# Moving one normalisation to GpSimd in a four-layer graph network, with the third stage's steps respread and written out

## The chip, the core and the metric

The kernel runs on one NeuronCore of a Trainium2 chip. The engines work side by side and each runs its own instructions in order: TensorE (PE in the profile; PEld is its weight load), VectorE (DVE), ScalarE (ACT), GpSimd (POOL) and SyncE (SP), which only issues transfers here. They wait for each other on semaphores. The metric is the device time of one execution in microseconds; the median of several runs is compared.

## What is computed

The input is `x` of 64 batches by 128 nodes by 128 features and a 128 by 128 matrix `adj`. Four layers follow each other, and each adds its graph network's output to its input and normalises over the features:

```python
x = _layernorm(x + _L0_gnn_ref(x, adj, ...))   # two batch norms around a hidden layer
x = _layernorm(x + _L1_gnn_ref(x, W, adj, bias))   # the convolution
x = _layernorm(x + _L2_gnn_ref(...))           # two mixings, then four LSTMs
x = _layernorm(x + _L3_gnn_ref(...))           # attention over 256 edges

def _layernorm(x, axis=-1, eps=1e-05):
    m = jnp.mean(x, axis=axis, keepdims=True)
    v = jnp.var(x, axis=axis, keepdims=True)
    return (x - m) / jnp.sqrt(v + eps)

def _L1_gnn_ref(x, W, adj, bias):
    adj_0 = jnp.diag(jnp.diagonal(adj)); adj_1 = jnp.triu(adj, k=1); adj_2 = jnp.tril(adj, k=-1)
    h = jnp.einsum('bjf,kfo->kbjo', x, W)
    out = einsum(adj_0, h[0]) + einsum(adj_1, h[1]) + einsum(adj_2, h[2])
    return out + bias[None, None, :]
```

## The kernel before

The program is a row of blocks, and all engines meet at the end of each. The change touches one block only, the convolution block. It takes what layer 0's network left (`OP`, kept in `XS`), ends layer 0 (second batch norm, transpose, residual, layernorm) and computes all of layer 1. It works on 16 tiles of four batches (512 columns). A tile `t` passes through these stages, each a small function of one engine:

- ACT `norm_y` (L859): batch norm of the tile into `yT`. PE `turn` (L830): four transposes into `pTr`.
- DVE `stats0` (L890, L131, L136): `z0` = `pTr` + the input tile, then mean and variance of each of the four batches. ACT `root0` (L141): square root of the variance.
- DVE `apply0` (L161, L164): reciprocal `rs`, then four instructions of 128 columns, one for each batch, that write the normalised `x1`.
- ACT `high` (L865) copies `x1` into the fp32r tile `x1_hi`; POOL `low` (L810) writes the rest, `x1_lo`; POOL `add_bias` (L815) writes `x1` + bias into `XS` as layer 1's residual.
- PE `mix` (L840 to L842): for each batch three matmuls with the split adjacency into the bank `pMx[b]`. ACT `copy_mixed` (L875): four copies to `mixed`. PE `product` (L850): 24 matmul passes into `pO`.
- DVE `stats1` (L905, L131, L136): `z1` = `pO` + `XS`, then its statistics. ACT `root1` (L141). DVE `shift1` (L147, L149): `rs` and `sh` = -mean*rs. ACT `apply1` (L155): four instructions that write the normalised tile to `XS`.

`pipeline(eng, n, stages)` sets the order on each engine. It is called once for every engine with pairs (delay, stage), and in step `u` the engine does each stage, in the order listed, for tile `u - delay`. The first steps are written out, the middle ones are a hardware loop of four steps a turn, and the last are written out again. `straight` asks for more steps to be written out. Tiles have two slots (`s = t % 2`), and waits such as `dve.wait_ge(lo_done, t - 1)` keep a slot until its last reader is done. After its 16 tiles POOL does two more small products for the next block (`dst1h`, L821), the second waiting for the first:

```python
pipeline(pool, NT, [(2, low), (2, add_bias)])
pipeline(pe, NT, [(1, turn), (3, product), (2, mix)])
pipeline(act, NT, [(2, high), (0, norm_y), (1, root0), (5, apply1), (2, copy_mixed), (4, root1)])
pipeline(dve, NT, [(1, stats0), (5, shift1), (1, apply0), (4, stats1)])
```

Of the kernel before, what the change touches and what calls it, by code (L numbers as in the profile page):

```python
# [5 lines left out]
ALU = mybir.AluOpType  # L6
ACT = mybir.ActivationFunctionType
# [30 lines left out]
def pipeline(eng, n, stages, straight=0):  # L38

    depth = max(delay for delay, _ in stages)
    peel = -(-max(depth + 1, straight) // STEPS) * STEPS

    def step(t):
        for d, stage in stages:
            if 0 <= t - d < n:
                stage(t - d, (t - d) % 2, (t - d) // 2, ((t - d) // GT, (t - d) % GT))

    for t in range(peel):  # L50
        step(t)
    with eng.Fori(peel // STEPS, n // STEPS) as turn:
        for u in range(STEPS):
            for d, stage in stages:
                stage(STEPS * turn + (u - d), (u - d) % 2, STEPS // 2 * turn + (u - d) // 2,
                      (STEPS // GT * turn + (u - d) // GT, (u - d) % GT))
    for t in range(n, n + depth):
        step(t)


def late(t):

    return not isinstance(t, int) or t >= 2
# [201 lines left out]
def adj_resnorm_kernel(nc, x, adj, W1, b1, g1, be1, W2, b2, g2, be2, W3, bias3, Wg0, bg0, Wg1, bg1,  # L265
# [5 lines left out]
    with Scope(nc) as top:  # L271
# [508 lines left out]
        with Scope(nc) as sc:  # L780
# [7 lines left out]
            z1 = sc.sb("z1", [P, 2, TB, P])  # L788
            pool_chain = sc.sem("pool_chain_c")
            n0, n1 = Norm(sc, "n0", eps[:, 0:1]), Norm(sc, "n1", eps[:, 0:1])  # L790
            pTr = [sc.ps(f"pTr{i}") for i in range(2)]
            pMx = [sc.ps(f"pMx{i}") for i in range(4)]
            pO = [sc.ps(f"pO_c{i}") for i in range(2)]
            hi_done, lo_done = sc.sem("hi_done_c"), sc.sem("lo_done_c")
            y_done, tr_done, z0_done, x1_done, xb_done, mx_done, mixed_done, prod_done, z1_done, x2_done = (
                sc.sem(n) for n in ("y_done", "tr_done", "z0_done", "x1_done", "xb_done", "mx_done", "mixed_done", "prod_done", "z1_done", "x2_done"))
            with nc.Block() as block:
                @block.sync
                def _(sp):
# [5 lines left out]

                @block.gpsimd
                def _(pool):
                    def low(t, s, j, at):
                        pool.wait_ge(hi_done, t + 1)
                        pool.tensor_tensor(x1_lo[:, s, :, :], x1[:, s, :, :], x1_hi[:, s, :, :].bitcast(F32), ALU.subtract).then_inc(lo_done, 1)  # L810

                    def add_bias(t, s, j, at):

                        pool.wait_ge(x1_done, TB * t + TB)
                        pool.tensor_tensor(XS[:, ds(t * TB, TB), :], x1[:, s, :, :],  # L815
                                           bias3_all[:, :].unsqueeze(1).broadcast_to([P, TB, P]), ALU.add).then_inc(xb_done, 1)
                    pipeline(pool, NT, [(2, low), (2, add_bias)])

                    link = Chain(pool, pool_chain)
                    for c in range(EC):  # L820
                        link(pool.tensor_tensor(dst1h[:, c, :], dst1h[:, c, :], picked_rows[:, c, :], ALU.mult))  # L821

                @block.tensor
                def _(pe):
                    def turn(t, s, j, at):
                        pe.wait_ge(y_done, t + 1)
                        if late(t):
                            pe.wait_ge(z0_done, t - 1)
                        for b in range(TB):
                            ins = pe.transpose(pTr[s][:, P * b:P * b + P], yT[:, s, P * b:P * b + P], ident[:, :])  # L830
                        ins.then_inc(tr_done, 1)

                    def mix(t, s, j, at):
                        pe.wait_ge(lo_done, t + 1)
                        for b in range(TB):
                            if late(t):
                                pe.wait_ge(mixed_done, TB * t + b - 3)
                            elif t:
                                pe.wait_ge(mixed_done, b + 1)
                            pe.matmul(pMx[b][:, 0:3 * P], x1_hi[:, s, b, :], splitT_hi[:, :, :], start=True, stop=False)  # L840
                            pe.matmul(pMx[b][:, 0:3 * P], x1_hi[:, s, b, :], splitT_lo[:, :, :], start=False, stop=False)
                            pe.matmul(pMx[b][:, 0:3 * P], x1_lo[:, s, b, :], splitT_hi[:, :, :], start=False, stop=True).then_inc(mx_done, 1)  # L842

                    def product(t, s, j, at):
                        if late(t):
                            pe.wait_ge(z1_done, t - 1)
                        for b in range(TB):
                            pe.wait_ge(mixed_done, TB * t + b + 1)
                            for k in range(3):
                                ins = pe.matmul(pO[s][:, P * b:P * b + P], mixed[:, s, k, b, :], W3s[:, k, :], start=(k == 0), stop=(k == 2))  # L850
                        ins.then_inc(prod_done, 1)
                    pipeline(pe, NT, [(1, turn), (3, product), (2, mix)])

                @block.scalar
                def _(act):
                    def norm_y(t, s, j, at):
                        if late(t):
                            act.wait_ge(tr_done, t - 1)
                        act.activation(yT[:, s, :], tile_of(OP, t), ACT.Identity, scale=aff2[:, 2:3], bias=aff2[:, 3:4]).then_inc(y_done, 1)  # L859

                    def high(t, s, j, at):
                        act.wait_ge(x1_done, TB * t + TB)
                        if late(t):
                            act.wait_ge(mx_done, TB * t - TB)
                        act.copy(x1_hi[:, s, :, :], x1[:, s, :, :]).then_inc(hi_done, 1)  # L865

                    def root0(t, s, j, at):
                        n0.root(act, t, s)

                    def copy_mixed(t, s, j, at):  # L870
                        for b in range(TB):
                            act.wait_ge(mx_done, TB * t + b + 1)
                            if late(t) and b == 0:
                                act.wait_ge(prod_done, t - 1)
                            act.copy(mixed[:, s, :, b, :], pMx[b][:, 0:3 * P].rearrange("p (k i) -> p k i", k=3)).then_inc(mixed_done, 1)  # L875

                    def root1(t, s, j, at):
                        n1.root(act, t, s)

                    def apply1(t, s, j, at):  # L880
                        n1.apply_act(act, z1[:, s, :, :], XS[:, ds(t * TB, TB), :], t, s, x2_done)

                    pipeline(act, NT, [(2, high), (0, norm_y), (1, root0), (5, apply1), (2, copy_mixed), (4, root1)])

                @block.vector
                def _(dve):
                    def stats0(t, s, j, at):
                        dve.wait_ge(tr_done, t + 1)
                        dve.wait_ge(x_in[s], 16 * j + 16)
                        dve.tensor_tensor(z0[:, s, :, :], pTr[s][:, :].rearrange("p (b d) -> p b d", b=TB), xs[:, s, :, :], ALU.add).then_inc(z0_done, 1)  # L890
                        dve.wait_ge(z0_done, t + 1)
                        n0.stats(dve, z0[:, s, :, :], t, s)

                    def apply0(t, s, j, at):
                        if late(t):
                            dve.wait_ge(lo_done, t - 1)
                            dve.wait_ge(xb_done, t - 1)
                        n0.apply(dve, z0[:, s, :, :], x1[:, s, :, :], t, s, x1_done)

                    def stats1(t, s, j, at):  # L900
                        dve.wait_ge(prod_done, t + 1)
                        dve.wait_ge(xb_done, t + 1)
                        if late(t):
                            dve.wait_ge(x2_done, TB * t - TB)
                        dve.tensor_tensor(z1[:, s, :, :], pO[s][:, :].rearrange("p (b d) -> p b d", b=TB), XS[:, ds(t * TB, TB), :], ALU.add).then_inc(z1_done, 1)  # L905
                        dve.wait_ge(z1_done, t + 1)
                        n1.stats(dve, z1[:, s, :, :], t, s)

                    def shift1(t, s, j, at):
                        n1.shift(dve, t, s)  # L910

                    pipeline(dve, NT, [(1, stats0), (5, shift1), (1, apply0), (4, stats1)])

        zero_scope.__exit__(None, None, None)

# [679 lines left out]
```

## Time and profile before

| | us |
|---|---|
| median of 3 runs (713.58 to 717.75) | 716.09 |
| the profiled execution, its own time | 714.72 |
| span of its trace, first to last instruction | 713.0 |
| busy in the span: PE / DVE / ACT / POOL | 637.2 / 546.5 / 499.0 / 238.7 |
| convolution block, from `norm_y` of tile 0 to the end of the last `apply1` | 92.8 to 203.9 |

Times in a timeline row count from the start of the span. A row gives the start, the length in microseconds, the engine, the line, the operation with output and inputs, and in brackets how long the engine sat idle before it and what released it. An instruction's length includes its start-up and its tail, so two neighbours on one engine can overlap by some hundredths.

### The profile page before, as it was taken

The numbers are of one execution on the slowest core, as the hardware profiler recorded it, in microseconds if no ns is written. First come the engines' busy times: TensorE is split into PE (matmuls) and PEld (weight loads), VectorE is DVE, ScalarE is ACT, GpSimd is POOL, SyncE is SP. The second block draws the span as 40 slices with busy tenths as digits, with TensorE's granted clock in tenths as the row PEclk, the third lists the DMA queues.
The fourth block names the chain that finished last, engine by engine and source line by source line (L and its number), as shares of the span: only waits on it lengthen the run. The fifth ranks groups of instructions, "written<-read, shape, count | busy, mean of one in ns | idle before, by whom it ended". The sixth has DMA issues, their size and how long they took to land. (4 is left out here: it accounts for less than half of the span.)

```text
span 713.0 us, 12471 instructions
## 1 busy us (share of the span) xinstructions
PE 637.2 (89%) x3662; PEld 531.5 (75%) x3662; DVE 546.5 (77%) x1437; ACT 499.0 (70%) x1021; POOL 238.7 (33%) x223
## 2 busy tenths in 40 slices
PE   7997949998869987989989999999966999989994
PEld 6883449888858876767768999987755777759894
DVE  4985868999846674778787888877766989847896
ACT  3886747878756657777787776766545999934666
POOL 5024224334404452443443333333235666300000
PEclk9998979999989998999999999999995999999998
DMA  5630011111000000000000000000000000000122
GB/s 149 172 88 29 0 31 50 40 45 44 1 1 1 0 1 0 1 0 0 0 1 0 1 1 1 1 0 1 1 0 1 3 5 4 11 12 28 48 75 89
DMA packets 32633, 16.73 MB, mean 23 GB/s; under 512 B 1949, under 2 KB 32585, under 8 KB 32585
## 3 DMA queue, kind: packets, MB, share of 16 engines
q1 hardware_dynamic: 31528, 15.63, 7.5%
q10 hardware_dynamic: 1056, 0.52, 0.2%
q8 instruction: 23, 0.38, 0.2%
q14 instruction: 26, 0.21, 0.1%
HBM read 11.69 MB, written 4.46 MB: 23 GB/s over the span
## 5 line engine op out<-in xcount | busy, mean ns | idle before, releaser
L1202 ACT ACTIVATE G<-pG,lstm_b 128x512 f32<-128x512 f32 (+1 forms) x252 | 155.8, 635 | 67.4 <-PE pG L1191 56.6
L1191 PE MATMUL pG<-H_hi,WT_hi 128*128 128x512 f32 (+2 forms) x252 | 96.5, 383 | 14.9 <-POOL H_lo L1263 9.1
L1191 PE MATMUL pG<-H_hi,WT_lo 128*128 128x512 f32 (+2 forms) x252 | 95.5, 379 | 0.0
L1191 PE MATMUL pG<-H_lo,WT_hi 128*128 128x512 f32 (+2 forms) x252 | 95.3, 378 | 0.0
L1263 POOL TENSOR_TENSOR H_lo<-G,H_hi 128x512 f32 (+2 forms) x36 | 49.5, 1376 | 91.7 <-DVE H_hi L1232 91.7
L1266 POOL TENSOR_TENSOR S_lo<-G,S_hi 128x512 fp32r<-128x512 f32 (+1 forms) x36 | 45.5, 1263 | 80.2 <-DVE S_hi L1234 80.2
L1191 PEld LDWEIGHTS pG<-H_hi,WT_hi 128*128 128x128 f32 x252 | 48.4, 192 | 25.9 <-issue 13.1
L1229 DVE TENSOR_TENSOR G<-G 128x512 f32<-128x512 f32 (+1 forms) x72 | 45.1, 626 | 20.0 <-ACT G L1208 18.2
L131 DVE BATCH_NORM_STATS2 n_st<-z 128x6 f32<-128x128 f32 x256 | 55.8, 281 | 2.2
L1191 PEld LDWEIGHTS pG<-H_hi,WT_lo 128*128 128x128 f32 x252 | 48.3, 192 | 8.6
L1191 PEld LDWEIGHTS pG<-H_lo,WT_hi 128*128 128x128 f32 x252 | 48.5, 192 | 7.7
L1191 PE MATMUL pG<-S_hi,WT_hi 128*128 128x512 f32 (+1 forms) x144 | 52.0, 361 | 0.0
L1191 PE MATMUL pG<-S_hi,WT_lo 128*128 128x512 f32 (+1 forms) x144 | 51.9, 361 | 0.0
L1191 PE MATMUL pG<-S_lo,WT_hi 128*128 128x512 f32 (+1 forms) x144 | 51.9, 360 | 0.0
L1249 DVE TENSOR_TENSOR S_c<-G 128x512 f32<-128x512 f32 (+1 forms) x36 | 47.2, 1310 | 3.8
L1208 ACT ACTIVATE G<-S_c 128x512 f32<-128x512 f32 (+1 forms) x72 | 41.5, 577 | 7.8 <-DVE S_c L1249 7.4
L850 PE MATMUL pO_c<-W3s,mixed 128*128 128x128 f32 x384 | 46.7, 278 | 0.3 <-DVE z L905 0.3
L850 PEld LDWEIGHTS pO_c<-W3s,mixed 128*128 128x128 f32 x384 | 44.1, 192 | 2.1 <-DVE z L905 0.6
L810 POOL TENSOR_TENSOR x_lo<-x,x_hi 128x512 fp32r<-128x512 f32 x16 | 20.3, 1269 | 73.3 <-ACT x_hi L865 73.3
L1252 DVE TENSOR_TENSOR S_c<-G 128x512 f32<-128x512 f32 (+1 forms) x36 | 26.1, 726 | 23.6 <-ACT G L1202 23.3
L1242 DVE TENSOR_TENSOR G<-G,S_c 128x512 f32<-128x512 f32 (+1 forms) x36 | 35.2, 977 | 10.3 <-ACT G L1202 9.2
L141 ACT ACTIVATE n_sd<-n_mv,eps 128x4 f32<-128x4 f32 x64 | 19.0, 297 | 33.5 <-DVE n_mv L136 33.0
(234 smaller groups left out, 1681.2 us busy)
## 6 DMA issues: line engine op xcount, KB each, us to landing
xs_c<-in_x_dram SPq DMA_DIRECT2D x16, 256.0 KB, 2.8
out_dram<-os_ SPq DMA_DIRECT2D x16, 256.0 KB, 2.3
xs_a<-in_x_dram SPq DMA_DIRECT2D x14, 256.0 KB, 3.1
Wn<-in_L_gnn_Wih_dram SPq DMA_DIRECT2D x4, 256.0 KB, 3.9
Wn<-in_L_gnn_Whh_dram SPq DMA_DIRECT2D x3, 256.0 KB, 2.9
xs_a<-in_x_dram ACTq DMA_DIRECT2D x2, 256.0 KB, 3.8
score_rows<-sT SPq DMA_DIRECT2D x16, 16.0 KB, 1.4
eT<-score_rows SPq DMA_DIRECT2D x2, 128.0 KB, 2.1
```

The costliest lines, as they stand in the source:

```text
L131: dve.bn_stats(self.st[:, s, b, :], z[:, b, :]).then_inc(self.stats_done, 1)
L810: pool.tensor_tensor(x1_lo[:, s, :, :], x1[:, s, :, :], x1_hi[:, s, :, :].bitcast(F32), ALU.subtract).then_inc(lo_done, 1)
L850: ins = pe.matmul(pO[s][:, P * b:P * b + P], mixed[:, s, k, b, :], W3s[:, k, :], start=(k == 0), stop=(k == 2))
L1191: ins = pe.matmul(cols(pG[ts.slot][g], ts), w, h, start=(i == 0), stop=(i == len(parts) - 1))
L1202: act.activation(cols(G[:, ts.slot, g, :], ts), cols(pG[ts.slot][g], ts), ACT.Tanh if g == G_ else ACT.Sigmoid, bias=lstm_b[:, 4 * ts.pi + ...
L1208: act.activation(cols(G[:, ts.slot, G_, :], ts), cols(S_c[:, ts.place, :], ts), ACT.Tanh).then_inc(tanh_done, 1)
L1229: dve.tensor_tensor(h, cols(G[:, ts.slot, O, :], ts), cols(G[:, ts.slot, G_, :], ts), ALU.mult).then_inc(h_done, 1)
L1242: dve.tensor_tensor(f_, f_, cell, ALU.mult).then_inc(fc_done, 1)
L1249: dve.tensor_tensor(cell, f_, i_, ALU.add).then_inc(cell_done, 1)
L1252: dve.tensor_tensor(cell, i_, g_, ALU.mult).then_inc(cell_done, 1)
L1263: pool.tensor_tensor(ts.windows(H_lo), h.rearrange("p (w b) -> p w b", b=GB), ts.windows(H_hi).bitcast(F32), ALU.subtract).then_inc(lo_don ...
L1266: pool.tensor_tensor(cols(S_lo[:, ts.place, :], ts), h, cols(S_hi[:, ts.place, :], ts).bitcast(F32), ALU.subtract).then_inc(lo_done, 1)
```

## The change

Layer 0's normalisation moves from DVE to POOL: DVE computes only `rs` and `sh` (`shift0`), and POOL does the four instructions of `x1`, as z*rs + sh. Of layer 1's normalisation POOL does one batch of four and ACT three. The delays run to 6 in place of 5, so a tile passes through seven steps, and on POOL and ACT all steps are written out, with no loop. The order of stages on each engine changes.

```diff
+            BA = 3
                 def _(pool):
+                    def apply0(t, s, j, at):
+                        if late(t):
+                            pool.wait_ge(lo_done, t - 1)
+                            pool.wait_ge(xb_done, t - 1)
+                        pool.wait_ge(n0.sh_done, t + 1)
+                        for b in range(TB):
+                            pool.tensor_scalar(x1[:, s, b, :], z0[:, s, b, :], n0.rs[:, s, b:b + 1], n0.sh[:, s, b:b + 1],
+                                               ALU.mult, ALU.add).then_inc(x1_done, 1)
                     def low(t, s, j, at):
                         pool.wait_ge(hi_done, t + 1)
+                        if late(t):
+                            pool.wait_ge(mx_done, TB * t - TB)
...
+                    def apply1(t, s, j, at):
+                        pool.wait_ge(n1.sh_done, t + 1)
+                        for b in range(BA, TB):
+                            pool.tensor_scalar(XS[:, TB * t + b, :], z1[:, s, b, :], n1.rs[:, s, b:b + 1], n1.sh[:, s, b:b + 1],
+                                               ALU.mult, ALU.add).then_inc(x2p_done, 1)
-                    pipeline(pool, NT, [(2, low), (2, add_bias)])
+                    pipeline(pool, NT, [(2, apply0), (2, add_bias), (6, apply1), (2, low)], straight=NT)
...
-                    pipeline(pe, NT, [(1, turn), (3, product), (2, mix)])
+                    pipeline(pe, NT, [(1, turn), (4, product), (3, mix)])
...
-                        n1.apply_act(act, z1[:, s, :, :], XS[:, ds(t * TB, TB), :], t, s, x2_done)
+                        act.wait_ge(n1.sh_done, t + 1)
+                        for b in range(BA):
+                            act.activation(XS[:, TB * t + b, :], z1[:, s, b, :], ACT.Identity, scale=n1.rs[:, s, b:b + 1],
+                                           bias=n1.sh[:, s, b:b + 1]).then_inc(x2_done, 1)
-                    pipeline(act, NT, [(2, high), (0, norm_y), (1, root0), (5, apply1), (2, copy_mixed), (4, root1)])
+                    pipeline(act, NT, [(0, norm_y), (1, root0), (6, apply1), (2, high), (5, root1), (3, copy_mixed)], straight=NT)
...
                     def stats0(t, s, j, at):
+                        if late(t):
+                            dve.wait_ge(x1_done, TB * t - TB)
...
-                        n0.apply(dve, z0[:, s, :, :], x1[:, s, :, :], t, s, x1_done)
+                    def shift0(t, s, j, at):
+                        n0.shift(dve, t, s)
...
-                            dve.wait_ge(x2_done, TB * t - TB)
+                            dve.wait_ge(x2_done, BA * (t - 1))
+                            dve.wait_ge(x2p_done, (TB - BA) * (t - 1))
...
-                    pipeline(dve, NT, [(1, stats0), (5, shift1), (1, apply0), (4, stats1)])
+                    pipeline(dve, NT, [(1, stats0), (5, stats1), (1, shift0), (5, shift1)])
```

Line numbers of the changed kernel are a little higher than those of before (L810 becomes L823, L815 becomes L828).

On POOL, one step in the middle of the block stood like this before (`x_lo` is the fp32 rest of a tile, `XS<-x,bias_all` the residual):

```order
L810 TENSOR_TENSOR x_lo<-x,x_hi 128x512 [waits hi_done_c]
L814 ISA
L815 ISA [waits x1_done]
L815 TENSOR_TENSOR XS<-x,bias_all 128x512
L809 REGISTER_ALU
```

The same place, one step with all its stages, stands like this in the changed kernel (`x<-z,n_rs,n_sh` is one batch of layer 0's normalisation, `XS<-z,n_rs,n_sh` the one batch of layer 1's):

```order
L816 TENSOR_SCALAR x<-z,n_rs,n_sh 128x128 [waits n0_sh_done,xb_done,lo_done_c]
L816 TENSOR_SCALAR x<-z,n_rs,n_sh 128x128 x3
L828 TENSOR_TENSOR XS<-x,bias_all 128x512 [waits x1_done]
L834 TENSOR_SCALAR XS<-z,n_rs,n_sh 128x128 [waits n1_sh_done]
L823 TENSOR_TENSOR x_lo<-x,x_hi 128x512 [waits mx_done,hi_done_c]
```

Five instructions were added to POOL's step, and the residual, which now waits for POOL's own four, stands ahead of `x_lo`.

At the end of POOL's 16 tiles it stood like this before, with the two products for the next block (`dst1h`) last:

```order
L810 TENSOR_TENSOR x_lo<-x,x_hi 128x512 [waits hi_done_c]
L815 TENSOR_TENSOR XS<-x,bias_all 128x512 [waits x1_done]
L821 TENSOR_TENSOR dst1h<-dst1h,picked_rows 128x128
L821 TENSOR_TENSOR dst1h<-dst1h,picked_rows 128x128 [waits pool_chain_c]
L797 UNCONDITIONAL_BRANCH [waits pool_chain_c]
```

In the changed kernel, where the `dst1h` line is L840, the same place reads (the count of four stands for the last four tiles):

```order
L823 TENSOR_TENSOR x_lo<-x,x_hi 128x512 [waits mx_done,hi_done_c]
L834 TENSOR_SCALAR XS<-z,n_rs,n_sh 128x128 [waits n1_sh_done] x4
L840 TENSOR_TENSOR dst1h<-dst1h,picked_rows 128x128
L840 TENSOR_TENSOR dst1h<-dst1h,picked_rows 128x128 [waits pool_chain_c]
L799 UNCONDITIONAL_BRANCH [waits pool_chain_c]
```

The two products now stand behind layer 1's last normalisation, where before only a residual was ahead of them.

On DVE, one step of before, from `z0` (`z<-pTr,xs_c`) to the statistics of `z1` (`z<-pO_c,XS`):

```order
L890 TENSOR_TENSOR z<-pTr,xs_c 128x512 [waits x_in_c0,tr_done]
L131 BN_STATS n_st<-z 128x6 [waits z0_done]
L131 BN_STATS n_st<-z 128x6 x3
L134 MEMSET n_spare 128x1 [waits n0_stats_done]
L136 BN_AGGR n_mv<-n_st 128x2 x4
L147 RECIPROCAL n_rs<-n_sd 128x4 [waits n1_sd_done]
L149 SCALAR_TENSOR_TENSOR n_sh<-n_mv,n_rs 128x4 [waits n1_rs_done]
L161 RECIPROCAL n_rs<-n_sd 128x4 [waits n0_sd_done,xb_done,lo_done_c]
L164 TENSOR_SCALAR x<-z,n_mv,n_rs 128x128 [waits n0_rs_done]
L164 TENSOR_SCALAR x<-z,n_mv,n_rs 128x128 x3
L905 TENSOR_TENSOR z<-pO_c,XS 128x512 [waits x2_done,xb_done,prod_done]
```

And the changed kernel from `z1` of one step to `z0` of the next:

```order
L927 TENSOR_TENSOR z<-pO_c,XS 128x512 [waits x2_done,x2p_done,xb_done,prod_done]
L132 BN_STATS n_st<-z 128x6 [waits z1_done]
L132 BN_STATS n_st<-z 128x6 x3
L135 MEMSET n_spare 128x1 [waits n1_stats_done]
L137 BN_AGGR n_mv<-n_st 128x2 x4
L148 RECIPROCAL n_rs<-n_sd 128x4 [waits n0_sd_done]
L150 SCALAR_TENSOR_TENSOR n_sh<-n_mv,n_rs 128x4 [waits n0_rs_done]
L148 RECIPROCAL n_rs<-n_sd 128x4 [waits n1_sd_done]
L150 SCALAR_TENSOR_TENSOR n_sh<-n_mv,n_rs 128x4 [waits n1_rs_done]
L914 TENSOR_TENSOR z<-pTr,xs_c 128x512 [waits x1_done,x_in_c0,tr_done]
```

The four 128-column instructions are gone, one small product came, both statistics stand ahead of both small pairs, and `z0` waits for POOL's `x1` of two tiles earlier.

## Rows read from the trace of the kernel before

**Rows 1.** Busy time by stretch: PE, PEld, DVE, ACT, POOL (instructions), clock, DMA share, GB/s.

```profile
92.80:204.20 111.40, 91.76 (x640) 86.46 (x640) 92.65 (x433) 81.30 (x192) 41.09 (x34) 0.95 0.11 34
174.75:180.96 6.21, 5.64 (x41) 5.30 (x41) 5.82 (x27) 4.96 (x12) 2.51 (x3) 1.00 0.12 35
```

**Rows 2.** Timeline of DVE, one step in the middle of the block.

```profile
178.56 0.66 DVE L890 TENSOR_TENSOR z<-pTr,xs_c 128x512 f32<-128x512 f32 x1
...
180.63 0.21 DVE L149 SCALAR_TENSOR_TENSOR n_sh<-n_mv,n_rs 128x4 f32<-128x4 f32 x1
...
181.22 1.71 DVE L164 TENSOR_SCALAR x<-z,n_mv,n_rs 128x128 f32<-128x128 f32 x4
...
184.76 0.66 DVE L890 TENSOR_TENSOR z<-pTr,xs_c 128x512 f32<-128x512 f32 x1
```

**Rows 3.** Timeline of PE, one early step and the start of a later one.

```profile
107.36 0.42 PE L840 MATMUL pMx<-splitT_hi,x_hi 128*128 128x384 f32 x1
...
109.99 2.84 PE L850 MATMUL pO_c<-W3s,mixed 128*128 128x128 f32 x24
112.59 0.42 PE L840 MATMUL pMx<-splitT_hi,x_hi 128*128 128x384 f32 x1
...
180.96 0.44 PE L840 MATMUL pMx<-splitT_hi,x_hi 128*128 128x384 f32 x1 [0.57 <-POOL x_lo L810]
```

**Rows 4.** Timeline of POOL, the same step as in rows 2.

```profile
179.56 1.27 POOL L810 TENSOR_TENSOR x_lo<-x,x_hi 128x512 fp32r<-128x512 f32 x1 [3.70 <-ACT x_hi L865]
180.78 1.29 POOL L815 TENSOR_TENSOR XS<-x,bias_all 128x512 f32 x1
```

**Rows 5.** Timeline of POOL in the block ahead of the convolution.

```profile
63.10 0.61 POOL L746 TENSOR_SCALAR src1h<-iota_row,scol 128x128 f32<-128x128 f32 x1
63.69 0.60 POOL L747 TENSOR_SCALAR dst1h<-iota_row,scol 128x128 f32<-128x128 f32 x1
64.26 0.92 POOL L748 TENSOR_SCALAR same<-srow,scol 128x256 f32<-128x256 f32 x1
65.28 0.60 POOL L746 TENSOR_SCALAR src1h<-iota_row,scol 128x128 f32<-128x128 f32 x1
```

**Rows 6.** Groups by line and form, POOL, whole span: count, busy us, mean ns.

```profile
L1313 POOL COPY XS<-x 128x512 f32<-128x512 f32 x8 | 4.9, 611 | 6.3 <-ACT x L155 6.3
...
L757 POOL TENSOR_SCALAR restart<-restart 128x255 f32<-128x255 f32 x1 | 1.1, 1119 | 0.1
...
L537 POOL TENSOR_SCALAR key_row<-idx_row 128x256 f32<-128x256 f32 x1 | 0.9, 857 | 0.1
L534 POOL CAST idx_row<-idx_row_i 128x256 f32<-128x256 int32 x2 | 0.8, 396 | 0.1
```

**Rows 7.** Timeline of DVE, the first tile's layer 0 normalisation.

```profile
97.43 1.12 DVE L164 TENSOR_SCALAR x<-z,n_mv,n_rs 128x128 f32<-128x128 f32 x4
```

**Rows 8.** Timeline of all engines, the end of the block.

```profile
193.31 0.45 PE L840 MATMUL pMx<-splitT_hi,x_hi 128*128 128x384 f32 x1 [0.57 <-POOL x_lo L810]
...
194.46 1.00 POOL L821 TENSOR_TENSOR dst1h<-dst1h,picked_rows 128x128 f32<-128x128 f32 x2
...
195.50 2.84 PE L850 MATMUL pO_c<-W3s,mixed 128*128 128x128 f32 x24
...
199.43 0.69 DVE L905 TENSOR_TENSOR z<-pO_c,XS 128x512 f32<-128x512 f32 x1
...
202.23 1.65 ACT L155 ACTIVATE XS<-z,n_sh,n_rs 128x128 f32<-128x128 f32 x4 [0.44 <-DVE n_sh L149]
```

**Rows 9.** Timeline of ACT, around the step of rows 2.

```profile
176.32 1.58 ACT L875 COPY mixed<-pMx 128x384 f32<-128x384 f32 x4
178.67 0.30 ACT L141 ACTIVATE n_sd<-n_mv,eps 128x4 f32<-128x4 f32 x1 [0.78 <-DVE n_mv L136]
178.88 0.60 ACT L865 CAST x_hi<-x 128x512 fp32r<-128x512 f32 x1
```

More of the change, by code:

```diff
@@ L51, in pipeline @@
         step(t)
[L52 to L56, printed above, removed]
+    if peel < n:
+        with eng.Fori(peel // STEPS, n // STEPS) as turn:
+            for u in range(STEPS):
+                for d, stage in stages:
+                    stage(STEPS * turn + (u - d), (u - d) % 2, STEPS // 2 * turn + (u - d) // 2,
+                          (STEPS // GT * turn + (u - d) // GT, (u - d) % GT))
     for t in range(n, n + depth):
@@ L794, in adj_resnorm_kernel @@
             hi_done, lo_done = sc.sem("hi_done_c"), sc.sem("lo_done_c")
-            y_done, tr_done, z0_done, x1_done, xb_done, mx_done, mixed_done, prod_done, z1_done, x2_done = (
-                sc.sem(n) for n in ("y_done", "tr_done", "z0_done", "x1_done", "xb_done", "mx_done", "mixed_done", "prod_done", "z1_done", "x2_done"))
+            y_done, tr_done, z0_done, x1_done, xb_done, mx_done, mixed_done, prod_done, z1_done, x2_done, x2p_done = (
+                sc.sem(n) for n in ("y_done", "tr_done", "z0_done", "x1_done", "xb_done", "mx_done", "mixed_done", "prod_done", "z1_done", "x2_done", "x2p_done"))
             with nc.Block() as block:
@@ L892, in stats0 @@
                         n0.stats(dve, z0[:, s, :, :], t, s)
[L894 to L897, printed above, removed]
-                        n0.apply(dve, z0[:, s, :, :], x1[:, s, :, :], t, s, x1_done)
+                    def shift0(t, s, j, at):
+                        n0.shift(dve, t, s)
                     def stats1(t, s, j, at):
```

## The prediction

> **What bounds the kernel now.** The change touches the convolution block alone, so I read that block's busy times first. In its 111.4 us DVE (92.65) and PE (91.76) are the busy engines, ACT has 81.3 and POOL 41.1; in one middle step of 6.21 us DVE is busy 5.82 and POOL 2.51 [rows 1]. Then the timelines of that step. DVE starts `z0` at 178.56 and the next one at 184.76, 6.20 us later, and 1.71 of it are the four instructions of `x1` [rows 2]. PE waits 0.57 us a step, for POOL's `x_lo` [rows 3]. POOL sits idle 3.70 us before that `x_lo`, waiting for ACT's copy, which waits for `x1` of DVE [rows 4]. So DVE sets the step, and PE's wait follows from it. What PE could do by itself is seen in an early step that has no `stats1` yet: from the first matmul of one tile at 107.36 to the next at 112.59 it waited for nothing and took 5.23 us [rows 3]. DVE's step can therefore shrink by 0.98 us before PE sets the pace, unless POOL does.
>
> **DVE and ACT.** DVE loses the four instructions (1.71) and gains one small product of 0.21 [rows 2]: 5.82 - 1.71 + 0.21 = 4.32 us a step [rows 1]. ACT loses one normalisation of four, 0.41 of 1.65 [rows 8], and has 4.96 - 0.41 = 4.55. Both are below PE's 5.23.
>
> **POOL, the term that decides.** It keeps `x_lo` and the residual, and gains five tensor-scalar instructions of 128 columns, with two operations and two column pointers each. Call the length of one d. From start to start, `x_lo` to residual is 180.78 - 179.56 = 1.22 [rows 4], and the residual (1.29) I take as 1.24. A neighbour starts about 0.02 before the recorded end of a tensor-scalar (63.10 to 63.69 for 0.61), but one that waits for a result of POOL itself starts 0.10 after it (64.26 + 0.92 to 65.28) [rows 5]; the residual now waits so for `x1`. A step is 5d - 0.08 + 0.10 + 1.24 + 1.22 = 5d + 2.48, and 4d + 2.50 in the first four tiles, which have no layer 1 batch yet.
>
> This form does not appear in the trace, so d is bounded. One operation with one pointer takes 0.60 on 128 columns and 0.92 on 256 [rows 5], 2.5 ns a column. On 256 columns a plain number in place of the pointer gives 0.857, so a pointer costs 0.065; two operations with plain numbers on 255 columns took 1.119, so the second operation costs 0.262 there [rows 6], 0.13 on 128 if it goes by columns.
> - Lowest by this form: the second operation and pointer are free, d = 0.60.
> - One pointer's price for both: 0.60 + 0.13 = 0.735. Two: 0.80.
> - Highest: the 0.262 does not depend on columns, 0.60 + 0.262 + 0.065 = 0.93.
>
> I take 0.77, between the two middle ones, because the only row with two operations is the one that 0.735 and 0.80 are scaled from. POOL's step is then 5 x 0.77 + 2.48 = 6.33 us, a little over the 6.20 of now: POOL takes DVE's place as the bound, and PE waits about 1.1 us a step.
>
> Against that stands the Trainium skill, GPSIMD Engine Reference, section Elementwise — side-by-side cycle accounting: a tight loop with one input reaches 1.8 cycles an element, 769 ns for 512. By that the 128 columns take 0.19 us, an estimate, and d with the start-up of rows 5 about 0.47. The one-operation rows here, at 2.5 ns a column, are slower than its 1.5.
>
> **The sum, along the block.** The first `x1` began at 97.43 [rows 7]; there the small product (0.16 to 0.21) now stands, then a hand-over of 0.08 (178.88 + 0.60 to 179.56) [rows 4, 9]: POOL starts at 97.7. Four tiles without layer 1 and eleven with it lie between the starts of tile 0 and tile 15: 97.7 + 4(4d + 2.50) + 11(5d + 2.48) = 135.0 + 71d. From there tile 15 passes on:
> - POOL's four `x1`, hand-over, ACT's copy (0.51 before its next instruction starts), a root (0.20), and the first copy of tile 14's `mixed` (0.47) with a hand-over of 0.05 [rows 9]: 4d + 1.25. ACT now does `high` before the copies, so `product` of tile 14 waits for them, and `mix` of tile 15 stands behind it on PE.
> - `product` of tile 14, 109.99 to 112.59 = 2.60 [rows 3]; `mix` of tile 15, 2.19, and `product`, 2.84 with its tail [rows 8]; hand-over 0.08.
> - `stats1`, root, `shift1` until layer 1's last normalisation starts: 199.43 to 202.23 = 2.80 [rows 8].
> - POOL's last batch, d, and behind it the two `dst1h` products, 1.00, with 0.09 between. They cost nothing before, at 194.46, under PE's work [rows 8]; now their cover, ACT's three batches of 1.24, ends 0.6 us earlier than they.
>
> The end is 135.0 + 71d + 5d + 12.85 = 147.85 + 76d. At 0.77 it is 206.4. Before it was 202.23 + 1.65 = 203.88 [rows 8]: **+2.5 us**. The profiled execution took 714.72, so 717.2; it lay 1.4 below the median of the three, and 716.1 + 2.5 is 718.6. I say 718. Each 0.01 of d is worth 0.76 us, and d = 0.74 is no change.
>
> What I cost at nothing: the loops' absence on POOL and ACT (their steps have 3.7 and 0.8 us of waits that hide sequencing [rows 4, 9]); SP's input loads, released by `z0`, a step ahead of use; DVE's new wait of `z0` for `x1` of two tiles earlier, behind which `stats1` and both shifts stand (from the end of that `x1` to the start of the one that needs the shift POOL spends 2 x 6.33 - 3.0 = 9.6 us, and DVE's step is 4.3; at PE's beat it would still be over 8); and the seventh step, which lengthens the way of a tile and not the beat, counted above in the last tile's way.
>
> **The rivals.** A change within 0.5%, 3.6 us, is about what a measurement of this kernel can't tell from none.
> - *Forecast, POOL sets the beat near the old one*: d from 0.69 to 0.785, -3.6 to +3.6. Chance 0.32.
> - *The second operation and pointer are free or nearly so*: d = 0.60, a step of 5.5, end 147.85 + 45.6 = 193.5, -10.4 us, 704.3. For it: the start-up and memory traffic may be all that is paid. Against it: the row at 1.119. Decides below d = 0.69. Chance 0.27.
> - *POOL streams this form like its copies*: a copy of 512 columns takes 0.611 and a cast of 256 0.396 [rows 6], 0.84 ns a column, 0.29 for 128; with two pointers d = 0.42. Then PE's 5.23 binds. The first `product` starts at 97.7 + 4.18 + 2.93 = 104.8, fourteen beats later tile 14's at 178.0, and the tail of 2.60 + 2.19 + 2.84 + 0.08 + 2.80 + 1.51 gives 190.0: -13.9 us, 700.8. The skill's figure above ends there too. Against it every tensor-scalar row of POOL. Chance 0.08.
> - *Slower: every added pointer and operation is paid*: d from 0.785, at 0.80 +4.8 us (719.5), at 0.93 +14.6 (729.3). Chance 0.28.
> - *Slower, by a new wait*: POOL's `x_lo` waits for ACT's copy of the `x1` that POOL has just made. Cover is the residual and the layer 1 batch, 1.24 + 0.77 = 2.0 us, against 0.76 for hand-over, copy, hand-over. It decides when ACT comes to the copy over 1.25 us late, as its list has `norm_y`, a root and three batches ahead of it; the next tile's `x1` stands behind it, so each us more costs 12 us in all. Against it: ACT has 1.8 us free in a step of 6.33. Chance 0.05.
>
> **Numbers.** Slower by over 0.5%: 0.28 + 0.05 = 0.33. Faster: 0.27 + 0.08 = 0.35. Same: 0.32. The three lie close, because one unmeasured duration decides. The likeliest single case is the forecast, by itself 711 to 720 (3.6 either way, from the own time and from the median). The range reaches down to d = 0.60 and leaves out the copy-like case (0.08); upward it leaves out the top of the slow cases (about 0.07), beyond d = 0.90: 705 to 727.
>
> **What would show it.** POOL's group of `x1` with its mean of 0.77, x64, and the same for its 16 batches of layer 1. POOL busy some 103 us in this block, up from 41, and hardly idle between tiles 4 and 15; `z0` to `z0` 6.3 us; DVE busy near 4.3 a step, waiting for POOL or ACT; PE's `mix` no longer waiting on `x_lo` alone, but `product` on ACT's `mixed`; the two `dst1h` as the block's last work. It is wrong if a POOL instruction of `x1` is under 0.69 or over 0.79, if POOL still idles before `x_lo`, or if DVE's small ops wait on ACT so that shifts come late.

## The result, and the profile after

The changed kernel's median is 708.72 us (six runs, 707.17 to 709.75). The kernel before, run beside it, has 715.73 (six runs, 713.58 to 717.75). The ratio is 0.9901, interval 0.9878 to 0.9924: 7.0 us faster. The prediction was 718, which is 2 us above the median before; the time went the other way.

I call the stretch from the first `norm_y` to the first DVE instruction of the next block "the block": 92.82 to 204.18 before, 94.56 to 199.36 after, so 111.36 and 104.80, 6.56 us less. What lies ahead of `norm_y` moves by up to 2 us between traces (92.5 to 94.6), so I compare blocks with blocks and medians with medians. Busy times of the block and of one middle step, from `x_lo` to `x_lo` (columns as in [rows 1]; the trace after):

```profile
94.56:199.36 104.80, 90.14 (x640) 86.50 (x640) 81.06 (x384) 73.11 (x176) 76.30 (x114) 0.93 0.12 36
163.68:169.45 5.77, 5.50 (x43) 5.23 (x42) 5.38 (x26) 4.48 (x11) 4.72 (x7) 1.00 0.15 45
```

POOL is busy 76 us of the block and 4.7 of a step, not 103 and 6.3. Over ten middle steps, `x_lo` to `x_lo`, the beat is 5.79 us (123.55 to 181.43) against 6.25 before (123.26 to 185.78). DVE is busy 5.38 in the step although it should have little over 4.3 left. POOL's groups in the block (columns as in [rows 6]; these answer to [rows 4, 5]):

```profile
L816 POOL TENSOR_SCALAR x<-z,n_rs,n_sh 128x128 f32<-128x128 f32 x64 | 27.8, 448 | 18.7 <-DVE n_sh L150 18.7
L828 POOL TENSOR_TENSOR XS<-x,bias_all 128x512 f32<-128x512 f32 x16 | 20.5, 1283 | 1.3
L823 POOL TENSOR_TENSOR x_lo<-x,x_hi 128x512 fp32r<-128x512 f32 x16 | 20.4, 1274 | 11.0 <-ACT x_hi L884 11.0
L834 POOL TENSOR_SCALAR XS<-z,n_rs,n_sh 128x128 f32<-128x128 f32 x16 | 7.2, 449 | 8.6 <-DVE n_sh L150 8.6
```

The added instruction takes 0.448 us, where I took 0.77. POOL therefore waits: for DVE's small product, and for ACT's copy before `x_lo`. Now DVE's own groups, the small product `n_sh` alone:

```profile
L150 DVE SCALAR_TENSOR_TENSOR n_sh<-n_mv,n_rs 128x4 f32<-128x4 f32 x32 | 16.4, 511 | 1.1
```

It had taken 0.21 in [rows 2]. Thirty-two at 0.16 would be 5.1 us; they take 16.4, 11.3 us too much. The timelines of DVE, POOL and ACT around one step show when, in that order:

```profile
157.85 0.14 DVE L148 RECIPROCAL n_rs<-n_sd 128x4 f32<-128x4 f32 x1
158.02 1.14 DVE L150 SCALAR_TENSOR_TENSOR n_sh<-n_mv,n_rs 128x4 f32<-128x4 f32 x1
...
159.28 0.16 DVE L150 SCALAR_TENSOR_TENSOR n_sh<-n_mv,n_rs 128x4 f32<-128x4 f32 x1
159.59 0.69 DVE L914 TENSOR_TENSOR z<-pTr,xs_c 128x512 f32<-128x512 f32 x1
...
161.68 0.69 DVE L927 TENSOR_TENSOR z<-pO_c,XS 128x512 f32<-128x512 f32 x1
...
163.79 1.18 DVE L150 SCALAR_TENSOR_TENSOR n_sh<-n_mv,n_rs 128x4 f32<-128x4 f32 x1
```

```profile
157.87 1.27 POOL L823 TENSOR_TENSOR x_lo<-x,x_hi 128x512 fp32r<-128x512 f32 x1 [1.22 <-ACT x_hi L884]
159.36 1.73 POOL L816 TENSOR_SCALAR x<-z,n_rs,n_sh 128x128 f32<-128x128 f32 x4 [0.22 <-DVE n_sh L150]
161.18 1.29 POOL L828 TENSOR_TENSOR XS<-x,bias_all 128x512 f32<-128x512 f32 x1
162.45 0.45 POOL L834 TENSOR_SCALAR XS<-z,n_rs,n_sh 128x128 f32<-128x128 f32 x1
163.68 1.27 POOL L823 TENSOR_TENSOR x_lo<-x,x_hi 128x512 fp32r<-128x512 f32 x1 [0.78 <-ACT x_hi L884]
```

```profile
161.63 0.30 ACT L142 ACTIVATE n_sd<-n_mv,eps 128x4 f32<-128x4 f32 x1 [1.16 <-DVE n_mv L137]
161.84 1.25 ACT L902 ACTIVATE XS<-z,n_sh,n_rs 128x128 f32<-128x128 f32 x3
163.00 0.61 ACT L884 CAST x_hi<-x 128x512 fp32r<-128x512 f32 x1
```

The product that starts at 158.02, inside `x_lo`, ends at 159.16, just behind `x_lo` (159.14). The next one, at 159.28, takes 0.16. I call this the hold. It closes a ring, in which each member waits for the one ahead: `x_lo` starts 157.87, holds the product, `z0` follows at 159.59 (1.72 later), its statistics let ACT's root start at 161.63 (2.04), ACT's list then has the root (0.21), three batches (1.16) and the copy with hand-over (0.68), and `x_lo` starts at 163.68. The sum is 5.81, the beat. Without the hold it would be some 1.0 shorter, below PE's 5.23.

### The profile page after: what moved, and what is told of

It is laid out like the page before. It is cut to its first block and busy times, and to the rows that moved or that the text cites. A ratio compares the mean times of both kernels' runs of the same rounds, so it can differ in the third digit from the quotient of the medians.

```text
span 708.0 us, 12367 instructions
## 1 busy us (share of the span) xinstructions
PE 636.0 (90%) x3662; PEld 531.9 (75%) x3662; DVE 534.4 (75%) x1389; ACT 490.7 (69%) x1005; POOL 273.7 (39%) x303
## 5 line engine op out<-in xcount | busy, mean ns | idle before, releaser
L1213 PEld LDWEIGHTS pG<-H_hi,WT_hi 128*128 128x128 f32 x252 | 48.4, 192 | 26.0 <-issue 13.1
L968 POOL TENSOR_TENSOR H_lo<-h,H_hi 128x512 fp32r<-128x512 f32 (+1 forms) x16 | 24.5, 1534 | 27.5 <-DVE H_hi L1071 27.5
```

Of the source, the lines that this page charges most:

```text
L968: pool.tensor_tensor(tile_in(H_lo, at), h2[:, s, :, :].rearrange("p b t -> p t b"), tile_in(H_hi, at).bitcast(F32), ALU.subtract).then_inc ...
L1213: ins = pe.matmul(cols(pG[ts.slot][g], ts), w, h, start=(i == 0), stop=(i == len(parts) - 1))
```

## The experiments

Three theories were to be told apart: the price of the added instruction alone decides (the sum as predicted), the hold, and ACT's order, in which `high` stands behind the next tile's root and the three batches. Unless said otherwise a kernel is the changed one with one edit. Ratios are to the kernel before, run beside them (medians 715.68, 714.76 and 714.99).

**The price by itself.** Nine extra POOL instructions on a scratch tile in the block ahead of the convolution, run once.

```diff
...
+                    for n in (128, 256, 512):
+                        link(pool.tensor_scalar(scr[:, 1, 0:n], scr[:, 0, 0:n], m, a, ALU.mult, ALU.add))
+                    link(pool.tensor_scalar(scr[:, 1, 0:128], scr[:, 0, 0:128], m, a, ALU.subtract, ALU.mult))
+                    link(pool.tensor_scalar(scr[:, 1, 0:128], scr[:, 0, 0:128], m, None, ALU.mult))
...
+                    link(pool.tensor_scalar(scr[:, 1, 0:256], scr[:, 0, 0:256], 0.0, FAR, ALU.is_gt, ALU.mult))
...
```

> The changed kernel with nine extra tensor-scalar instructions on POOL in the block ahead, each behind the one before, to be read one by one; its total time is not the question. If the prediction erred in the pointers or in scaling by columns, multiply-and-add with two pointers reads 0.45 us on 128 columns, about 0.6 on 256 and 1.0 on 512 (1.5 ns a column), and one multiply with a pointer still 0.60 on 128 and 0.92 on 256. If the 1.119 us row was dear for its comparison, is_gt with multiply on 256 columns reads 1.1 again and multiply-and-add with plain numbers on 256 about 0.6; if it was dear for two operations with plain numbers, both read 1.1.

POOL's groups there (m and a are column pointers; L763 mult, add; L764 subtract, mult; L765 and L766 one mult; L768 is_gt, mult with numbers; L767 mult, add with numbers; L769 mult, mult with a pointer and a number):

```profile
L768 POOL TENSOR_SCALAR scr<-scr 128x256 f32<-128x256 f32 x1 | 1.1, 1082 | 0.1
L766 POOL TENSOR_SCALAR scr<-scr,iota_col 128x256 f32<-128x256 f32 x1 | 0.9, 917 | 0.1
L764 POOL TENSOR_SCALAR scr<-scr,iota_col 128x128 f32<-128x128 f32 x1 | 0.8, 804 | 0.1
L763 POOL TENSOR_SCALAR scr<-scr,iota_col 128x512 f32<-128x512 f32 x1 | 0.8, 767 | 0.1
L765 POOL TENSOR_SCALAR scr<-scr,iota_col 128x128 f32<-128x128 f32 x1 | 0.6, 611 | 0.1
L763 POOL TENSOR_SCALAR scr<-scr,iota_col 128x256 f32<-128x256 f32 x1 | 0.5, 548 | 0.1
L763 POOL TENSOR_SCALAR scr<-scr,iota_col 128x128 f32<-128x128 f32 x1 | 0.4, 443 | 0.1
L767 POOL TENSOR_SCALAR scr<-scr 128x256 f32<-128x256 f32 x1 | 0.4, 404 | 0.1
L769 POOL TENSOR_SCALAR scr<-scr,iota_col 128x128 f32<-128x128 f32 x1 | 0.4, 377 | 0.1
```

On 128 columns mult, add takes 0.443 and subtract, mult 0.804, with the same two pointers. One mult alone takes 0.611, more than mult, add. So the price goes by which operations stand in the instruction, not by how many. From 128 to 512 columns the mult, add form grows by (767 - 443)/384 = 0.84 ns a column, the figure of POOL's copies in [rows 6].

**The dear form in the kernel.** Layer 0's `x1` as (z - mean)*rs, which is the form that my 0.80 was worked out for; the small product of layer 0 falls away.

```diff
-                            pool.tensor_scalar(x1[:, s, b, :], z0[:, s, b, :], n0.rs[:, s, b:b + 1], n0.sh[:, s, b:b + 1],
-                                               ALU.mult, ALU.add).then_inc(x1_done, 1)
+                            pool.tensor_scalar(x1[:, s, b, :], z0[:, s, b, :], n0.mv[:, s, b, 0:1], n0.rs[:, s, b:b + 1],
+                                               ALU.subtract, ALU.mult).then_inc(x1_done, 1)
...
```

> The changed kernel, but POOL computes layer 0 as (z - mean) * rs, so DVE's first small product (sh = -mean*rs, 128x4, both inputs in SBUF) is gone. Theory H (hold): in the changed kernel that product lasts 1.2 us in place of 0.16 a step, because it ends only when POOL's two-input x_lo ends; DVE is then back to back at 5.8 us a step. By H the next two-input product, layer 1's, comes 0.4 us later and may meet the rest of x_lo: 0.2 to 0.4 us a step come back over some 11 steps, 705 to 707 us in all. Theory O (order): the step is set by ACT, which does layer 0's root and layer 1's batches ahead of the copy that x_lo waits for, and the long product is only an effect of it: 708 to 709, as the changed kernel (708.7).

Median 715.89, ratio 1.0006 (0.9992 to 1.0021), block 111.83. I had meant it as a test of the small product and had not seen that it changes the price. Its groups on POOL:

```profile
L816 POOL TENSOR_SCALAR x<-z,n_mv,n_rs 128x128 f32<-128x128 f32 x64 | 50.1, 798 | 16.4 <-DVE n_rs L920 16.4
L834 POOL TENSOR_SCALAR XS<-z,n_rs,n_sh 128x128 f32<-128x128 f32 x16 | 7.2, 451 | 7.6 <-DVE n_sh L150 7.6
```

As a test of the prediction's sum it comes out close. That sum counts 64 instructions of layer 0 and 12 of layer 1: 147.85 + 64 x 0.798 + 12 x 0.451 = 204.3, 0.45 later than the 203.88 of before; the block is 0.47 longer. On the way, tile 15's first `x1` starts 94.8 us behind `norm_y`, where the sum has 95.0. The step should be 4 x 0.798 + 0.451 + 2.48 = 6.12 and is 6.14. At a price near 0.8 POOL does set the beat near the old one.

**The same, and layer 1's product in four pieces.** The dear form again, and `sh` of layer 1 as four one-column `tensor_scalar` on DVE.

```diff
...
+                        for b in range(TB):
+                            dve.tensor_scalar(n1.sh[:, s, b:b + 1], n1.mv[:, s, b, 0:1], n1.rs[:, s, b:b + 1], -1.0,
+                                              ALU.mult, ALU.mult).then_inc(n1.sh_done, 1)
```

> As the one before, and layer 1's product is done as four one-column tensor-scalar instructions with one tensor input each, so no small DVE instruction of the step has two inputs in SBUF. Theory H: nothing of DVE is held any more, DVE's step falls from 5.8 to about 4.8 us (four small instructions cost 0.3 to 0.5 in place of 0.16), PE's own beat of 5.23 binds: 11 steps by 0.55 = 6 us less than the changed kernel, 702 to 704. Theory O: no gain, 708 to 709.

718.6, ratio 1.0032 (1.0014 to 1.0049). It says nothing on the hold, since POOL is the bound here too: step 6.13, block 111.85 (94.32 to 206.17), that of the run above. Its other 2.7 us lie outside the block. In the traces they arise in layer 2's LSTMs: an activation of `G` starts 0.9 us later than in the run above at 343 (343.89 and 343.00) and 3.5 later at 381 (381.44 and 377.91). In that stretch the granted clock is 1.00 in the run above and, with falls to the lower of its two levels (1.2 and 2.4 GHz), 0.91 here (columns as in [rows 1], the run above first):

```profile
342.00:380.00 38.00, 33.99 (x150) 27.45 (x151) 29.62 (x43) 30.16 (x51) 17.00 (x13) 1.00 0.00 1
342.00:381.50 39.50, 35.46 (x143) 28.12 (x142) 28.84 (x41) 30.04 (x51) 16.44 (x13) 0.91 0.00 0
```

In the four microseconds ahead PE was busy 3.70 and 4.00, at 1.00 in both. The three executions of this kernel with a mean clock of 0.957 or 0.958 took 714.6, 714.7 and 716.6, no more than the kernel above.

**The hold removed, ACT's order kept.** POOL keeps the cheap form; layer 0's product becomes four one-column `tensor_scalar`, in the first kernel for layer 0 alone, in the second for both layers.

```diff
-                        n0.shift(dve, t, s)
+                        dve.wait_ge(n0.sd_done, t + 1)
+                        dve.reciprocal(n0.rs[:, s, :], n0.sd[:, s, :]).then_inc(n0.rs_done, 1)
+                        dve.wait_ge(n0.rs_done, t + 1)
+                        for b in range(TB):
+                            dve.tensor_scalar(n0.sh[:, s, b:b + 1], n0.mv[:, s, b, 0:1], n0.rs[:, s, b:b + 1], -1.0,
+                                              ALU.mult, ALU.mult).then_inc(n0.sh_done, 1)
...
```

> The changed kernel, with DVE's small product of layer 0 (sh, both inputs in SBUF) done as four one-column tensor-scalar instructions with one tensor input each; POOL's multiply-and-add stays at 0.45 us, and ACT's order stays. Theory H (the product is held until POOL's two-input x_lo ends, and that sets DVE's 5.8 us a step): 1.1 us of hold go, 0.4 come, layer 1's product may still meet the last 0.3 us of x_lo: 0.3 to 0.5 us a step less over 11 steps, 703 to 706. Theory O (ACT's order sets the step, the hold costs nothing): 708 to 709.

> As the one before, with layer 1's product done the same way, so that no small instruction of DVE can be held by POOL, for 0.4 us more of DVE's time. DVE needs then about 5.1 to 5.3 us a step with nothing held. Theory H: 702 to 705. Theory O: 708 to 709, or 1 to 3 more since DVE's small instructions grew.

704.56, ratio 0.9855 (0.9836 to 0.9875), block 100.59, step 5.34; and 705.07, 0.9863 (0.9841 to 0.9885), block 101.52, step 5.40. In the second the four pieces run under `x_lo` without being held (timelines of DVE and POOL):

```profile
159.68 0.58 DVE L923 TENSOR_SCALAR n_sh<-n_mv,n_rs 128x1 f32<-128x1 f32 x4
160.37 0.58 DVE L941 TENSOR_SCALAR n_sh<-n_mv,n_rs 128x1 f32<-128x1 f32 x4
...
159.57 1.28 POOL L823 TENSOR_TENSOR x_lo<-x,x_hi 128x512 fp32r<-128x512 f32 x1 [0.60 <-ACT x_hi L884]
```

The same numbers, made under the same `x_lo`, take 0.58 in place of 1.14, though they are four instructions for one. The block is 3.3 to 4.2 us shorter than after's, which is what the hold cost in this order. In the first kernel layer 1's product is still held at times (mean 0.44, x16), and it is not the slower of the two.

**ACT's order changed, the hold left possible.** `high` stands second on ACT, ahead of the root and the batches.

```diff
-                    pipeline(act, NT, [(0, norm_y), (1, root0), (6, apply1), (2, high), (5, root1), (3, copy_mixed)], straight=NT)
+                    pipeline(act, NT, [(0, norm_y), (2, high), (1, root0), (6, apply1), (5, root1), (3, copy_mixed)], straight=NT)
```

> The changed kernel with one stage moved on ACT: the copy x_hi stands ahead of layer 0's root and layer 1's three batches. Theory O: x_lo no longer waits 0.75 us a step for the copy and the step falls towards PE's 5.23: 702 to 704. Theory H: the small product is held by whichever two-input instruction POOL runs at that moment, the bias or x_lo, so DVE keeps its 5.6 to 5.8 us a step: 707 to 709.

702.59, ratio 0.9818 (0.9798 to 0.9838), block 99.77, step 5.30. Busy times of the block and of a middle step, then POOL and DVE in that step, then two starts of PE's `turn`:

```profile
93.53:193.30 99.77, 88.66 (x640) 86.28 (x640) 72.42 (x385) 73.44 (x176) 76.11 (x114) 0.93 0.13 38
158.28:163.38 5.10, 5.10 (x41) 5.06 (x40) 4.18 (x24) 4.19 (x12) 4.71 (x8) 1.00 0.11 30
```

```profile
158.28 1.29 POOL L823 TENSOR_TENSOR x_lo<-x,x_hi 128x512 fp32r<-128x512 f32 x1
159.88 1.74 POOL L816 TENSOR_SCALAR x<-z,n_rs,n_sh 128x128 f32<-128x128 f32 x4 [0.31 <-DVE n_sh L150]
...
159.52 0.16 DVE L150 SCALAR_TENSOR_TENSOR n_sh<-n_mv,n_rs 128x4 f32<-128x4 f32 x1
...
160.00 0.16 DVE L150 SCALAR_TENSOR_TENSOR n_sh<-n_mv,n_rs 128x4 f32<-128x4 f32 x1
...
159.97 0.60 PE L849 MATMUL pTr<-ident,yT_c 128*128 128x128 f32 x4
165.18 0.60 PE L849 MATMUL pTr<-ident,yT_c 128*128 128x128 f32 x4
```

`x_lo` no longer waits for the copy, and the products fall at its very end or behind it: the group's mean is 0.214 (x32). PE is busy the whole step and `turn` follows `turn` after 5.21 us, close to the 5.23 that [rows 3] gave for PE alone. So either edit breaks the ring, and this one ends the hold as well.

**Fewer batches of layer 1 on POOL, or more.** `BA` is how many of four ACT keeps: 2 and 4 in place of 3 (with 4, POOL's `apply1` falls away).

```diff
-            BA = 3
+            BA = 2
```

> The changed kernel with two of four batches of layer 1 on POOL in place of one (ACT two). If a ring through ACT's list sets the step (x_lo, product, z0, root, layer 1's batches, copy, x_lo), ACT's 0.41 us less before the copy shortens the step by about 0.4 over 11 steps: 704 to 705. If DVE alone sets it, with the product held by x_lo, it stays at 708 to 709. If POOL set it, as predicted, 0.43 more a step: 713 to 714.

> The changed kernel with no batch of layer 1 on POOL (ACT all four). The ring through ACT: 0.4 us a step more, 712 to 714. DVE alone: 708 to 709. POOL as the bound: 0.43 less a step, 703 to 705.

With 2: 705.84, ratio 0.987 (0.9845 to 0.9894), step 5.54. With 4: 707.69, 0.9893 (0.9869 to 0.9917), step 5.68. A shorter list on ACT shortens the ring, as expected. A longer one should have lengthened it, and didn't. With 4, layer 0's product gets through ahead of `x_lo`, and the one that is held is layer 1's (timelines of POOL and DVE):

```profile
157.69 1.27 POOL L823 TENSOR_TENSOR x_lo<-x,x_hi 128x512 fp32r<-128x512 f32 x1 [1.29 <-ACT x_hi L884]
...
157.39 0.16 DVE L150 SCALAR_TENSOR_TENSOR n_sh<-n_mv,n_rs 128x4 f32<-128x4 f32 x1
158.06 0.93 DVE L150 SCALAR_TENSOR_TENSOR n_sh<-n_mv,n_rs 128x4 f32<-128x4 f32 x1
158.91 0.68 DVE L914 TENSOR_TENSOR z<-pTr,xs_c 128x512 f32<-128x512 f32 x1
```

`z0` stands right behind it, so it starts 1.22 us after `x_lo` in place of 1.72, with no reciprocal and second product between. That takes 0.50 out of the ring, and the fourth batch puts 0.38 in (the four take 1.54, 161.15 to 162.69, where three took 1.16): 5.81 - 0.50 + 0.38 = 5.69, and the step is 5.68. I had taken which product is held as fixed.

**ACT in its loop again**, and **only layer 0's move to POOL**, from the kernel before with its delays, its order and all four batches of layer 1 on ACT (POOL written out in both: a loop on POOL was not tried).

```diff
-                    pipeline(act, NT, [(0, norm_y), (1, root0), (6, apply1), (2, high), (5, root1), (3, copy_mixed)], straight=NT)
+                    pipeline(act, NT, [(0, norm_y), (1, root0), (6, apply1), (2, high), (5, root1), (3, copy_mixed)])
...
```

> The changed kernel with ACT's middle steps in the hardware loop again, as before the change; POOL stays written out. If writing out is worth nothing, 708 to 709; if the loop's sequencing costs time on ACT, which has little slack ahead of its copy, up to 0.1 us an instruction, 709.5 to 712.

```diff
...
-                    pipeline(pool, NT, [(2, low), (2, add_bias)])
+                    pipeline(pool, NT, [(2, low), (2, add_bias), (1, apply0)], straight=NT)
...
-                    pipeline(dve, NT, [(1, stats0), (5, shift1), (1, apply0), (4, stats1)])
+                    pipeline(dve, NT, [(1, stats0), (5, shift1), (1, shift0), (4, stats1)])
```

> The kernel before with one part of the change alone: POOL does layer 0's four batches, DVE the reciprocal and the small product; delays, order of stages, ACT's four batches of layer 1 as before (five steps). If the move itself brings the gain, 707 to 710. If the respread to seven steps is needed, the way root, product, POOL's four, copy, x_lo, mix of one tile stands inside two steps, longer than with DVE by the hand-overs and POOL's 1.73 against 1.12 to 1.71 us: 714 to 718.

707.94, ratio 0.9894 (0.987 to 0.9918), block 104.79 as after: writing ACT out is worth nothing. And 706.38, ratio 0.9887 (0.986 to 0.9914), block 103.49: the move alone gives the whole gain. Respreading over seven steps, and layer 1's batch on POOL, add nothing to it that these runs could tell. In the move-only kernel the hold is seen against POOL's other two-input instruction, the residual (timelines of POOL and DVE):

```profile
157.38 1.29 POOL L816 TENSOR_TENSOR XS<-x,bias_all 128x512 f32<-128x512 f32 x1
...
157.41 1.28 DVE L150 SCALAR_TENSOR_TENSOR n_sh<-n_mv,n_rs 128x4 f32<-128x4 f32 x1
```

**Combinations.** `high` second on ACT, with the two `dst1h` products moved ahead of POOL's 16 tiles; and `high` second with all of layer 1 on ACT (`BA = 4`).

```diff
-                    pipeline(pool, NT, [(2, apply0), (2, add_bias), (6, apply1), (2, low)], straight=NT)
-
...
+                    pipeline(pool, NT, [(2, apply0), (2, add_bias), (6, apply1), (2, low)], straight=NT)
+
...
```

> The kernel with ACT's copy moved ahead (702.6), and POOL's two products for the next block put ahead of its 16 tiles, where POOL is idle, in place of behind them. In the changed kernel they are the block's last work, from 197.85 to 198.84, 0.2 us after ACT's last batch ends. By that 0.2 to 0.6 us less: 702.0 to 702.4, at the edge of what can be measured. If the block's end is set by something else: 702.6.

> The kernel with ACT's copy moved ahead, and all of layer 1's normalisation on ACT again. With PE at its own beat of 5.2 us, ACT's list of some 4.9 us a step just fits: 702 to 704 if the one batch of four on POOL is worth nothing once the order is right; 705 to 708 if ACT's 0.41 us more sets the step.

703.37, ratio 0.9832 (0.9814 to 0.985), block 99.50; and 702.46, 0.9816 (0.9799 to 0.9833), block 99.40. Neither can be told from `high` second by itself (702.59). The last has the lowest median, 12.5 us below the kernel before, with POOL doing layer 0 alone.

## Why the prediction was wrong

- **"I take 0.77": the step that failed.** The added instruction takes 0.448. I scaled the second operation's price from the only row with two operations, 1.119 [rows 6], which has a comparison in it; the same form measured 1.082 again, while mult, add on 256 columns takes 0.548 with pointers and 0.404 with numbers. So what was dear there is not the second operation. The forecast of a slower kernel, with POOL as the bound, rests on 0.77 alone. My lower bound for the form, 0.60, was wrong too: the rows it rests on, one operation each, are of a dearer kind. The rival with 0.42 came nearest to the price, and I gave it 0.08. The figure of the Trainium skill that stood beside it (GPSIMD Engine Reference, section Elementwise — side-by-side cycle accounting: 1.8 cycles an element, 769 ns for 512) agrees with this form in the total, 767 ns on 512, and not with a single mult, 917 on 256. It does not agree in the rate: 769 over 512 is 1.5 ns a column, an estimate from the Trainium skill's figure, and this form grows by 0.84 on top of some 0.34 us. So the 0.47 that I worked out from it lies near 0.448 by luck: its 0.19 for the columns is too much (128 x 0.84 = 0.11), and its start-up of 0.28 too little.
- **"POOL takes DVE's place as the bound": wrong by that price alone.** With 0.448 the step is 5 x 0.448 + 2.48 = 4.72, and POOL is busy 4.72. The rest of that sum held: with 0.798 in its place it is right to some 0.2 us. That 708.7 lies inside my 705 to 727 is luck: the low end stood for a d near 0.60 with POOL as the bound, and neither is so.
- **"d = 0.42, PE's 5.23 binds, 700.8": nearly the right price, yet the kernel stops at 708.7.** Of the 13.9 us that this rival gave the block, 6.6 came. Of the 7.3 that are missing, 5.1 lie in the fourteen beats between the first `product` and tile 14's (108.65 to 186.93, 78.28 in place of 73.2). What makes them longer is the hold, which no step of mine had, together with a wait that I had priced only apart from it: the rival "slower, by a new wait", `x_lo` for ACT's copy. It does wait, 8.2 us in ten steps (the waits between 120 and 180: total, times, longest):

```profile
ACT n_sd L142 <- DVE n_mv L137: 14.1, 13, 2.4
POOL x_lo L823 <- ACT x_hi L884: 8.2, 10, 1.3
DVE z L914 <- POOL x L816: 1.1, 2, 0.6
```

 ACT itself waits 14.1 us there for DVE's statistics, which the hold makes late. With the copy moved forward the floor is reached: the fourteen beats take 73.26 us, 5.23 each, the block is 99.77, 11.6 us less, and the medians differ by 13.1. Another 2.1 us lie ahead of the first `product`, in both kernels: it starts 14.1 us behind `norm_y`, where this rival has 12.0 (104.8 - 92.8). I had let it wait for ACT's list alone; what ends last there is PE's first `mix`, which starts when `x_lo`, now behind the residual, is done. The rows of PE and ACT and the busy times, with `high` second:

```profile
102.77 0.69 PE L859 MATMUL pMx<-splitT_hi,x_hi 128*128 128x384 f32 x1 [3.00 <-POOL x_lo L823]
107.01 0.48 ACT L894 COPY mixed<-pMx 128x384 f32<-128x384 f32 x1 [0.48 <-PE pMx L861]
102.77:107.62 4.85, 4.85 (x16) 4.75 (x17) 1.08 (x9) 2.65 (x7) 4.77 (x8) 0.50 0.18 54
107.62:180.88 73.26, 73.12 (x554) 71.84 (x554) 59.21 (x313) 58.67 (x143) 64.71 (x96) 1.00 0.14 41
```

 That `mix` runs at the lower level of the granted clock, after PE was busy 3.08 of the 9.24 us before it; from there on PE is busy nearly throughout, at 1.00.
- **A sign of the hold stood in the trace of before.** The product of [rows 2] ends at 180.84, 0.01 behind the end of `x_lo` in [rows 4] (179.56 + 1.27). Most of the sixteen took longer than 0.16 (shortest, median and longest in ns):

```profile
L149 DVE SCALAR_TENSOR_TENSOR n_sh<-n_mv,n_rs x16: 161/208/229, 118.1 to 202.0; 128x4 f32<-128x4 f32 x16
```

 I took 0.21 for its length, though it is one that began at the end of an `x_lo`; that the change would let it begin earlier in one I did not ask.
- **Right:** DVE is relieved (4.18 busy in a step once nothing holds it, where I had 4.32); the loop's absence on ACT costs and brings nothing (on POOL it was not tried); `z0`'s new wait for `x1` is small (two waits, 1.1 us, between 120 and 180); the `dst1h` products are the block's last work (197.85 + 0.99, ACT's last batches end at 198.63). Moving them away brought nothing that can be measured.

What stays open: why the clock falls in the LSTMs of the kernel with the dear form and four pieces for layer 1, and not in that of the one with the dear form alone; and why POOL's pairs of operations differ in price.

## What to carry to other kernels

Don't price an instruction by adding operations and pointers from rows with other operations: on POOL the pair decides, and one instruction with the pair itself, run by the side, settles it. When work moves to an engine, look not only at whether that engine becomes the bound but at which small instructions of the old engine now run beside it, and at what stands ahead of each hand-over copy in the list of the engine between. A kernel that gains half of its floor is worth a reordering: moving one stage in ACT's list gave 6.1 us more, where the whole change had given 7.0.

## What the runs showed of the hardware

- DVE's product of 128x4, with both inputs in SBUF, is held until a POOL instruction with two inputs ends: 1.14, 1.18 and 1.28 us in place of 0.16, each ending 0.02 behind it. In the changed kernel that holds for all fourteen that begin inside one. It isn't held by POOL's one-input `tensor_scalar` (160.00, 0.16, begun 0.12 after the first of four); no row of this block, in any run, shows one that begins later in it than that. DVE's `z1`, which has one input in PSUM, isn't held either (161.68, 0.69, inside the residual of 161.18 to 162.47), nor is a `tensor_scalar` with column pointers. The Trainium skill, SBUF — State Buffer, section Who interferes with whom, says that a DVE instruction with two SBUF inputs contends with a GpSimd instruction that reads SBUF, and calls the contention for their shared port pair an exclusive lock. The trace agrees for POOL's two-input instructions and shows none in the first 0.12 us of its `tensor_scalar`, which reads SBUF too.
- POOL's `tensor_scalar` on 128 columns takes 0.38 to 0.80 us by its operations: mult, mult with a pointer and a number 0.377, mult, add 0.443, one mult 0.611, subtract, mult 0.804.
